# First attention: VectorE's products of the first bank ahead of the sum over exps, and the lower half of the input right behind the reciprocal

**Trace summary.** How to read it: one execution, slowest core, us unless ns; L and a number is a source line. 1 busy time by engine, 2 the same in 40 slices (tenths; PEclk the granted TensorE clock), 3 DMA queues, 4 the chain that set the end, 5 groups by cost and what they waited for, 6 DMA issues and landing times.

```text
span 1676.0 us, 24009 instructions
## 1 busy us (share of the span) xinstructions
PE 1443.2 (86%) x7932; PEld 1100.3 (66%) x7932; DVE 1085.9 (65%) x2380; ACT 839.2 (50%) x1572; POOL 378.1 (23%) x288
## 2 busy tenths in 40 slices
PE   6799969999998799787888998998997986899565
PEld 5677857888877699665336555555665864889433
DVE  4688866665666577623665757657545566788776
ACT  1466643222212556323977986876882103344274
POOL 1344344223220455410010000000000000555302
PEclk9899979999999899988999999999998998899877
DMA  7433120000000200130000000000000010000001
GB/s 247 152 76 76 30 101 1 1 1 0 0 0 1 74 1 0 59 123 1 1 1 0 1 1 1 1 0 1 1 1 1 1 54 1 1 0 0 1 0 50
DMA packets 33382, 44.48 MB, mean 27 GB/s; under 512 B 11779, under 2 KB 29317, under 8 KB 30742
## 3 DMA queue, kind: packets, MB, share of 16 engines
q1 hardware_dynamic: 33302, 43.44, 7.8%
HBM read 41.34 MB, written 2.10 MB: 26 GB/s over the span
## 4 chain that ended last, share of the span: by engine, by line
PE 45%; issue 22%; DVE 20%; ACT 8%; POOL 5%; DVEq 1%; DMA 0%; POOLq 0%; ACTq 0%; SPq 0%
PE psum L276 8%; PE psum L278 7%; PE psum L277 7%; PE psum L1740 4%; PE psum L1789 4%; POOL f_h_lo L1299 3%; PE psum L1719 3%; PE psum L641 2%; DVE a_sm L706 2%; PE psum L494 2%; PE psum L486 1%; DVE a_sc L750 1%; ACT a_ring L1830 1%; PE psum L659 1%; ACT a_pr L898 1%
## 5 line engine op out<-in xcount | busy, mean ns | idle before, releaser
L1837 ACT ACTIVATE a_ring<-a_fT,a_txt 128x512 f32<-128x512 f32 x306 | 194.2, 711 | 2.8 <-PE psum L1740 2.8
L2020 DVE TENSOR_SCALAR a_ring<-a_fT,a_txt 128x512 f32<-128x512 f32 x310 | 128.7, 482 | 86.6 <-PE psum L1740 86.3
L1830 ACT ACTIVATE a_ring<-a_ring 128x2048 f32<-128x2048 f32 (+1 forms) x80 | 146.8, 1853 | 33.2 <-DVE a_ring L2020 32.8
L1740 PE MATMUL psum<-a_ring,a_wide 128*32 128x512 f32 x1232 | 153.6, 602 | 8.1 <-ACT a_ring L1830 5.7
L921 POOL TENSOR_TENSOR a_pr<-a_pr,a_rs 128x1232 f32<-128x1232 f32 x48 | 108.1, 2252 | 206.4 <-DVE a_rs L710 206.4
L1886 POOL TENSOR_TENSOR rstd<-ve,mhalf 128x4 f32<-128x4 f32 x12 | 13.0, 1086 | 551.8 <-DVE ve L1975 551.8
L276 PE MATMUL psum<-a_A,a_lnT 128*128 (+2 forms) x288 | 115.0, 399 | 22.8 <-DVE a_lnT_lo L761 21.4
L839 ACT ACTIVATE a_pT<-psum 128x512 fp32r<-128x512 f32 (+1 forms) x144 | 65.3, 487 | 112.4 <-PE psum L641 111.9
L1789 PE MATMUL psum<-f_wd,m_h 128*128 128x256 f32 x512 | 121.1, 379 | 0.3 <-DVE x L2100 0.2
L1789 PEld LDWEIGHTS psum<-f_wd,m_h 128*128 128x128 f32 x512 | 96.8, 189 | 16.4 <-issue 0.6
L277 PE MATMUL psum<-a_A_lo,a_lnT 128*128 (+2 forms) x288 | 103.8, 360 | 0.0
(11 more groups left out here) (325 smaller groups left out, 3764.7 us busy)
## 6 DMA issues: line engine op xcount, KB each, us to landing
a_fs<-in_fside SPq DMA_DIRECT2D x8, 1232.0 KB, 6.5
a_mk<-in_mask SPq DMA_DIRECT2D x4, 616.0 KB, 8.9
a_wk<-in_a_Wk SPq DMA_DIRECT2D x2, 1024.0 KB, 5.0
a_wv<-in_a_Wv SPq DMA_DIRECT2D x2, 1024.0 KB, 7.2
a_wqT<-in_a_WqT SPq DMA_DIRECT2D x2, 1024.0 KB, 9.4
a_wo<-in_a_Wo SPq DMA_DIRECT2D x2, 1024.0 KB, 10.9
x<-in_x SPq DMA_DIRECT2D x2, 1024.0 KB, 13.4
f_wg<-in_f_wg SPq DMA_DIRECT2D x1, 2048.0 KB, 8.4
```

Of the source, the lines that this page charges most:

```text
L1740: ins = eng.matmul(bank(RHO)[32 * q:32 * q + 32], wide[:, e, 31 - r:63 - r], ring[i % RING][:, q, :], start=k == 0, stop=r == last and e = ...
L1830: eng.activation(to[:, 0:len(ts), :], to[:, 0:len(ts), :], ACT.Tanh).then_inc(tanh_done, 1)
L1837: ins = eng.activation(to[:, q, :], fT[c % 2][:, e, :], ACT.Tanh, bias=txt[:, e, col:col + 1])
L2020: ins = eng.tensor_scalar(ring[i % RING][:, q, :], fT[c % 2][:, e, :], txt[:, e, col:col + 1], None, ALU.add)
```

**Starting point.**

- time, median of 3 runs (lowest to highest): 1678.68 us (1678.39 to 1682.38)
- the profiled execution: its time, its span: 1678.17 us, 1676.0 us
- busy: TensorE, VectorE, ScalarE, GpSimd: 1443.2, 1085.9, 839.2, 378.1 us
- 60 to 205 us: idle before the scores' matmuls, put to VectorE's lnT_lo: 17.8 us
- 60 to 205 us: idle before the sum over exps, put to ScalarE's exps: 12.0 us
- 60 to 205 us: idle before the first exp of a tile, put to VectorE's minimum: 16.7 us

**Task.**

```python
att = jnp.einsum('bhqd,bhkd->bhqk', q, k) / jnp.sqrt(jnp.float32(D_K))
att = att * attention_weights
att = jnp.where(attention_mask, -jnp.inf, att)
att = jax.nn.softmax(att, axis=-1)
out = jnp.einsum('bhqk,bhkd->bhqd', att, v)
...
x = x + _L0_xattn_ref(_layernorm(x, axis=-1), ctx_1024, ctx_1024, fside_Bx16xSxS2_0, mask_Bx16xSxS2_bk1, ...)
```

**Patch.** In VectorE's turn of the first attention, the products of the first bank go ahead of the sum over exps and its reciprocal, and the lower half of the input goes from behind the second bank's mask to right behind the reciprocal. No instruction is added or dropped.

```diff
                     if L.fside:
+                        of_scores(0)
                         sum_of_exps()
-                        of_scores(0)
+                        lower_input()
                         add_output()
                         input_statistics()
                         mask(0)
                         of_scores(1)
                         mask(1)
-                        lower_input()
                         of_scores(2)
                         mask(2)
                         normalise_input()
```

**Forecast.** The prediction took a loop of ScalarE's exps and VectorE's stretch to bound the first attention, no engine being full; 1.5 to 3.3 us over 15 periods, about 2.5 us off 1678.68, gave 1676.2 us, range 1672.0 to 1680.0.

**Effect.** New time over old: 0.9982, so close to no change.

| | before | after |
|---|---|---|
| time, median of 19 runs (lowest to highest) | 1678.56 us (1676.41 to 1682.65) | 1674.48 us (1672.42 to 1678.86) |
| ratio, with its 95% interval | | 0.9982 [0.9974, 0.9989] |
| the profiled execution: its time, its span | 1678.17, 1676.0 us | 1677.06, 1674.9 us |

The ratio stands for 3.0 us (1.8 to 4.4). The times after the change fall into two clusters: 11 of 19 lie from 1672.4 to 1674.8 us, 7 from 1677.1 to 1678.9 us, and one between.

What follows compares the result with a forecast made beforehand.

Steps and rivals of the forecast that it cites:

- 1.5 to 3.3 us for 15 tiles: First attention: an expected gain of 0.1 to 0.22 us a tile, over 15 periods 1.5 to 3.3 us.
- the loop of two engines: First attention: ScalarE's exps and VectorE's stretch from sum to first minimum, each waiting for the other, set 10.18 us a tile.
- TensorE's 0.99 us of waiting for the lower half: First attention: this wait goes and TensorE comes about 1 us sooner, but the 0.99 us is not won, being off the loop.
- these scores being complete before the exps end: First attention: TensorE's first scores are complete before the exps end, so 0.55 us of products fit into VectorE's 0.86 us idling.
- Net 0.22 us a tile: VectorE's stretch in the first attention: 0.55 us of products leave, 0.33 us of lower half enters, net gain 0.22 us.
- nearly without a gap: First attention: from the sum over exps to the first minimum, VectorE runs with almost no idle time.
- at most about 1 us: Start of the first attention: VectorE waits once for the second tile's transposes, costing at most about 1 us.
- The rival: First attention: lower half waits for ScalarE's copy, 0.5 us a tile, 8 us in all, to 1686.5 us; slower by over 0.3%: 0.12.

**Why the prediction was right, and where it was not.**

The time was forecast at 1676.2 us and within 0.3%, and it came out at 1674.48 us, 0.9982 of before. The number holds, but two of its terms were mis-sized and a third was missing, and they partly cancelled, so that part of the closeness is luck. The gain of 2.5 us was about the middle of 1.5 to 3.3 us for 15 tiles, with nothing taken off for the start of the stage, for which the prediction itself named up to 1 us.

**Main cause.** The first attention's pace is set by a loop of ScalarE's exps and VectorE's stretch from the sum over exps to the first minimum. The products of the first bank of scores with the given factor left that stretch for time in which VectorE had idled (0.86 us a tile, waiting for the exps), and a tile's period fell from 10.18 to 9.91 us by this alone. With that part alone, of the two that the change consists of, the kernel took 1675.13 us (0.9976 [0.9965, 0.9986]); with the lower half moved alone 1678.88 us (1.0006 [0.9992, 1.0019]). This step of the prediction, the loop of two engines, was right.

**TensorE's wait was not on the loop.** The prediction said that TensorE's 0.99 us of waiting for the lower half a tile would go and win nothing by itself. This held. With the lower half moved alone TensorE's wait for it vanished, and the tile's period stayed at 10.15 us, against 10.18 us: VectorE's stretch from the sum to the first mask's end grew by 0.21 us, from 4.40 to 4.61 us, and the stretch from the first exp to the next sum fell by 0.24 us, from 5.08 to 4.84 us. With the first bank moved alone most of the wait stayed (0.73 us) and the period fell to 9.91 us. In that order, though, VectorE's products, now ahead of the sum, idled 0.33 us for TensorE's scores, and no idle time for the exps was left before the sum: the reserve was used up. The prediction had counted on these scores being complete before the exps end; with the first bank moved alone the products could begin at 138.00 and the exps ended at 138.49, so the step held, with nothing to spare for the 0.55 us of products.

**The gain of a tile was mis-sized.** "Net 0.22 us a tile", 0.55 us of products out of the stretch and 0.33 us of lower half in, was the step that failed: the measured period went from 10.18 to 9.62 us, 0.56 us. One part that the prediction had not counted is on ScalarE: the lower half had stood between the second bank's minimum and the third bank, and the last exps waited for it. With it gone, the stretch from the first exp to the next sum fell from 5.08 to 4.84 us, which is ScalarE's own pace. A moved operation is paid for where it goes, and also gives back where it was. The rest, 0.33 us, is VectorE's stretch from the sum to the end of the first mask, 4.40 to 4.07 us. It only looks like the forecast's 0.22 us: the mask began 0.55 us sooner behind the sum (3.21 us in place of 3.76 us), and lost 0.22 us of that by taking longer. That VectorE had run "nearly without a gap" was not so: in this tile it had idled 0.18 us ahead of the products and 0.28 us behind the addition of the output (141.15), and neither gap is there after the change.

**GpSimd was overlooked.** VectorE's first mask, which has two inputs in SBUF, ended 0.49 to 0.51 us after the end of GpSimd's multiplication of the probabilities (2.25 us) in every tile from 100 to 185 us in which it began under it: in the tile shown it took 0.86 us after the change, 1.17 us with the first bank moved alone, and 0.64 us before, when it began after GpSimd's end. With GpSimd's work halved in the changed kernel (1.22 us, half of the heads left undivided), the mask took 0.64 us again and the period fell from 9.62 to 9.38 us. So the change moved the loop onto GpSimd in the steady tiles. It also made the lower half nearly free: with or without its 0.33 us in VectorE's stretch, the sum's start to the mask's end took 4.07 and 4.06 us.

The Trainium skill, page "SBUF — State Buffer", section "SBUF: two separate sides", says that VectorE and GpSimd share one pair of ports, taken as an exclusive lock for a whole instruction, and that a VectorE operation with two SBUF inputs needs it against a GpSimd operation that reads SBUF. The trace agrees: VectorE's operations with one input in PSUM ran under GpSimd's 2.25 us at their usual length (0.42 and 0.41 us), and the mask with two inputs in SBUF did not. That GpSimd's multiplication sets the mask's end is shown by halving it; that the ports are the reason rests on the page.

**The start cost more.** Forecast was "at most about 1 us" once. The first sum came 13.69 us after the attention's first instruction on VectorE before (53.65 to 67.34 us) and 15.78 us after (52.89 to 68.67 us), so 2.1 us. In the first turns VectorE now waits for ScalarE's copy of the input ahead of work that used to go on (the longest such wait was 0.33 us before), here in the timeline after the change:

```profile
55.92 0.42 DVE L761 TENSOR_TENSOR a_lnT_lo<-psum,a_lnT 128x256 fp32r<-128x256 f32 x1 [1.07 <-ACT a_lnT L892]
...
61.40 0.42 DVE L761 TENSOR_TENSOR a_lnT_lo<-psum,a_lnT 128x256 fp32r<-128x256 f32 x1 [2.06 <-ACT a_lnT L892]
```

Each part costs there by itself: 15.09 us with the first bank moved alone (53.21 to 68.30 us, with VectorE waiting 1.75 and 1.11 us for TensorE's scores), 16.22 us with the lower half moved alone (53.19 to 69.41 us). From the first sum to the last, 15 periods, the stage won 6.5 us (150.8 to 144.3 us), and 1.35 us at its end. With the 2.1 us lost at the start that makes 5.7 us. The 6.5 us are 0.43 us a period and not 0.56 us, as the first and last tiles had shorter periods before (9.85 and 9.92 us, and 9.54 to 9.56 us); in two of the first, GpSimd held the mask already, which took 1.67 us (69.74 and 79.59).

**The rival did not happen.** The fear was that TensorE would come no sooner, that the lower half would wait for ScalarE's copy, and that the loop would grow by 0.5 us a tile. The copy came 0.83 us after the sum's start (137.07 after 136.24), against 1.71 us before (140.18 after 138.47), and in the steady tiles VectorE did not wait for it.

**What was missing altogether: the later stages.** The attention won 5.7 us and the kernel 4.1 us by the medians, 3.0 us by the ratio. All four traces of the changed kernel lose 1.5 to 2.3 us between the attention and the ring stage (from TensorE's first matmul of L1740 to its first of L1789). In each, 35 to 45 us behind the attention's end, TensorE has a granted clock of 0.83 and issues 33 or 34 matmuls, where it had 1.00 and 48 before and with the first bank moved alone. And in two of four the ring stage has about 10 us at 0.50, which the one trace of each of the other orders does not have; it takes 144.8 and 144.9 us with them and 141.2 us without. This is where the two parts together, though 3.4 us better in the attention than the first bank alone (174.1 against 177.5 us), lose most of that in the kernel's time (1674.48 against 1675.13 us). Why the low clock falls there stays open: no run moved the start of a later stage by itself.

**What to carry to other kernels.**

Find the loop that sets the period by cutting it at its hand-overs (sum, mask, first exp) and look at what each engine in the stretch runs beside, GpSimd too: an operation taken out wins only until the next engine's work ends last. When an operation is moved, count what waits behind its old place as well as behind its new one. And for a gain of a few us far from the end of a long kernel, compare the later stages' lengths and their granted clock before the time is put down to the edit.

**What the runs showed of the hardware that was not expected.**

- The changed kernel, run four times unaltered, had its ring stage (L1740 to L1789) in 144.8, 144.9, 141.2 and 141.2 us, by one stretch at a granted clock of 0.50 (1.2 GHz) that came in two of four traces at a lull of TensorE. The Trainium skill, page "TensorE: Matmul & The Clock Gate", Part 1, names these two levels and says of a kernel's start that how many matmuls run at the lower one varies between runs of one kernel. The traces show such a variation some 850 us into the kernel, and 3.6 us is its size here.
- VectorE's mask ended 0.49 us after GpSimd's end in both orders in which it ran into it, whether it had begun 0.37 us (139.45 against 139.82) or 0.68 us (141.44 against 142.12) ahead of that end. By itself it takes 0.64 us. The second bank's mask has this in both kernels: it began under GpSimd's conversion of the mask (1.22 us, L940) and took 0.95 us (144.12 before, 141.56 after), again ending 0.49 us after GpSimd (144.58, 142.02). Whether that costs the kernel time was not tested.
